# Step sizes and decays in two halves, all decay matrices by GpSimd, and B turned ahead of the next projections in the first scan step

**Profile.** The page is one execution under the profiler, slowest core; times in us unless marked ns, Lnnn a source line. Parts: engine busy times, 40 slices in busy tenths (PEclk is TensorE's granted clock), DMA queues, the critical chain, the costliest instruction groups (busy, mean ns, idle before and its releaser), DMA issues. The chain is left out here.

```text
span 350.5 us, 8086 instructions
## 1 busy us (share of the span) xinstructions
PE 306.2 (87%) x2360; PEld 251.9 (72%) x2360; DVE 253.8 (72%) x588; ACT 182.0 (52%) x451; POOL 225.5 (64%) x204
## 2 busy tenths in 40 slices
PE   0686886989999999998979898999999999999970
PEld 0442322566776767866868898999999999999970
DVE  7918992499999999999774565766676666766630
ACT  2764578755857568575133444444444444444430
POOL 7760734760767677676701776768686868688684
PEclk9999899699999999999989999999999999999995
DMA  7999110421414235052231344434343444445340
GB/s 223 255 380 406 57 36 23 114 64 43 102 50 138 54 110 123 33 135 74 64 92 33 38 63 55 63 52 68 51 68 47 68 61 54 64 53 68 50 45 3
DMA packets 44646, 31.37 MB, mean 90 GB/s; under 512 B 6629, under 2 KB 41293, under 8 KB 44621
## 3 DMA queue, kind: packets, MB, share of 16 engines
q0 software_dynamic: 13568, 13.26, 20.4%
q1 hardware_dynamic: 28877, 16.77, 18.4%
q10 hardware_dynamic: 2176, 1.05, 1.1%
HBM read 13.59 MB, written 15.84 MB: 84 GB/s over the span
## 5 line engine op out<-in xcount | busy, mean ns | idle before, releaser
L525 POOL DMA_INDIRECT out<-work x71 | 116.1, 1636 | 41.5 <-issue 19.9
L1299 PE MATMUL bank<-work 128*128 128x128 f32 x852 | 117.1, 278 | 1.2 <-DVE work L923 0.8
L1299 PEld LDWEIGHTS bank<-work 128*128 128x128 f32 x852 | 108.2, 195 | 1.8 <-DVE work L923 1.0
L494 POOL DMA_INDIRECT sorted_rows<-rows,dest x64 | 68.9, 1076 | 24.0 <-issue 18.4
L1324 PE MATMUL bank<-xnT,work 128*128 128x128 f32 x426 | 59.3, 275 | 0.5 <-ACT work L721 0.5
L1053 DVE TENSOR_TENSOR work<-bank,work 128x384 f32<-128x384 f32 x71 | 39.5, 556 | 25.4 <-PE bank L1299 24.7
L721 ACT ACTIVATE work<-bank,work 128x128 f32<-128x128 f32 x71 | 26.1, 367 | 60.0 <-PE bank L1324 60.0
L1324 PEld LDWEIGHTS bank<-xnT,work 128*128 128x128 f32 x426 | 53.4, 192 | 0.7 <-issue 0.7
L803 DVE SCALAR_TENSOR_TENSOR work<-work,w_conv 128x512 f32<-128x512 f32 x72 | 52.4, 768 | 0.7
L1035 DVE COPY work<-w_exp 128x682 f32 x71 | 38.9, 548 | 15.5 <-issue 15.1
L713 ACT ACTIVATE work<-bank 128x384 f32<-128x384 f32 x71 | 34.8, 490 | 23.5 <-PE bank L1299 23.5
(11 more groups left out here) (156 smaller groups left out, 418.0 us busy)
## 6 DMA issues: line engine op xcount, KB each, us to landing
sorted_rows<-work POOLq DMA_DIRECT2D x9, 520.0 KB, 10.2
work<-sorted_rows SPq DMA_DIRECT2D x71, 65.0 KB, 1.9
work<-ecum_rows SPq DMA_DIRECT2D x16, 128.0 KB, 3.4
work<-work SPq DMA_DIRECT2D x16, 128.0 KB, 2.6
out<-acc SPq DMA_DIRECT2D x16, 128.0 KB, 2.7
w_exp<-in_w1T SPq DMA_DIRECT2D x1, 1364.0 KB
w_exp<-in_w2T SPq DMA_DIRECT2D x1, 1364.0 KB
out<-work POOLq DMA_INDIRECT x71, 3.3
```

What stands on the lines that cost most here:

```text
L494: gp.indirect_dma_start(out=sorted_rows, out_offset=bass.IndirectOffsetOnAxis(ap=dest[:, s, r:r + 1], axis=0), in_=rows[:, r, :], in_offse ...
L525: gp.indirect_dma_start(out=token_rows, out_offset=bass.IndirectOffsetOnAxis(ap=xin[w][:, D + 1:D + 2].bitcast(U32), axis=0), in_=yo[w], i ...
L1299: t = pe.matmul(to[:, P * k:P * k + P], weights[:, P * k:P * k + P], x, start=True, stop=True)
```

**Timings so far.**

- time, median of 3: 352.1 us (351.46 to 352.44)
- the profiled execution: 352.26 us, span 350.5 us, mean granted clock 0.97
- PE busy: 306.2 us (87%)
- DVE busy: 253.8 us (72%)
- ACT busy: 182.0 us (52%)
- POOL busy: 225.5 us (64%)

**Task.**

```python
x = L0_attn_u
xn = _layernorm(x)
# mamba: two heads of 128, state of 64
dt = softplus(zxbcdt[..., D_INNER + CONV_DIM:] + dt_bias)
xBC = silu(conv1d(xBC) + conv_b)            # x, B, C
state = state * exp(dt * A) + dt * x B^T;   y = C state + D x
mamba = rmsnorm(y * silu(z)) * norm_w @ out_proj_w.T
# experts: the two largest of 8 logits, softmax over the two
h = silu(xt @ w1[e].T) * (xt @ w2[e].T);    expert_out = h @ w3[e].T
out = x + mamba + sum over the two of route * expert_out
```

**Change tried.** Logits, dt and a are computed for the first 16 tiles and then for the last 16, and the logit rows of the first half go to PE and ScalarE before the last groups are normalized. GpSimd makes the decay matrices of all eight groups, those of groups 0 to 3 from the first half. PE and ScalarE weave the 16 decay sums and their exponentials with the projections of group 0. In the first scan step, ScalarE scales x before it takes silu of z, and PE turns B and multiplies it with C before the projections of group 1 (they stood ahead). Of the 64 scatters GpSimd issues 15 in the first step and 2 + 5 in the others, where 14 and 2 + 6 stood; a bank of PSUM changes hands.

```diff
         DECAYS = [(i, h) for i in range(QUADS) for h in range(HEADS)]
-        BY_SCALAR = [3, 6]
-        BY_GPSIMD = [i for i in range(QUADS) if i not in BY_SCALAR]
         FILLS = LIST // FILL
-        decay_bank = [bank[4], bank[7]]
+        decay_bank = [bank[4], bank[6]]
+
+        def half(t, k):
+
+            return t[:, HALF * Q * k:HALF * Q * (k + 1)]
...
-            def make_aU(k):
-
-                i = BY_GPSIMD[k]
-                if k >= 2:
-                    gp.wait_ge(p_D, HEADS * (BY_GPSIMD[k - 2] + 1))
-                gp.wait_ge(r_a, 1)
+            def make_aU(i):
+
+                gp.wait_ge(r_a, i // HALF + 1)
+                if i >= 2:
+                    gp.wait_ge(p_D, HEADS * (i - 1))
                 for h in range(HEADS):
-                    t = gp.affine_select(out=aU_v[k % 2][:, W * h:W * h + W].rearrange("p (m t) -> p m t", m=Q),
+                    t = gp.affine_select(out=aU_v[i % 2][:, W * h:W * h + W].rearrange("p (m t) -> p m t", m=Q),
                                          in_=quad(a_all, i)[:, :, h].unsqueeze(2).to_broadcast([P, Q, P]),
                                          compare_op=ALU.is_ge, fill=0.0, base=0, pattern=[[0, Q], [1, P]],
                                          channel_multiplier=-1)
                 t.then_inc(g_aU, 1)
 
-            for k in range(len(BY_GPSIMD)):
-                make_aU(k)
+            for i in range(QUADS):
+                make_aU(i)
 
...
             for i in range(1, QUADS + 2):
                 if i == 1:
                     take_over_b(gp)
-                scatter(2 if i > 1 else 14)
+                scatter(2 if i > 1 else 15)
                 if i >= 2:
                     gp.wait_ge(v_ms, i - 1)
                     if i >= 4:
                         gp.wait_ge(v_out, i - 3)
                     gp.tensor_tensor(rms[i % 2], ms[i % 2], neg_half[:, :], ALU.pow).then_inc(g_rms, 1)
-                    scatter(6)
+                    scatter(5)
             assert not all_rows
...
                     copy_xnT(i - 1)
+                if i == HALF + 1:
+                    copy_logit_rows(0)
+
+            def exp_dt(k):
+
+                act.wait_ge(r_abs, k + 1)
+                act.activation(half(sp_[3], k), half(sp_[2], k), ACT.Exp, scale=-1.0).then_inc(r_exp, 1)
+
+            act.wait_ge(wts, 128)
+            act.activation(exp_a[:, :], a_log[:, :], ACT.Exp).then_inc(r_na, 1)
+            exp_dt(0)
             copy_xnT(QUADS - 1)
-            copy_logit_rows(0)
             copy_logit_rows(1)
...
-            act.wait_ge(wts, 128)
-            act.activation(exp_a[:, :], a_log[:, :], ACT.Exp).then_inc(r_na, 1)
-            act.wait_ge(r_abs, 1)
-            act.activation(sp_[3], sp_[2], ACT.Exp, scale=-1.0).then_inc(r_exp, 1)
-            evac_pre(0, 0, range(CT))
-            act.wait_ge(r_cum, 1)
             C2 = TILES * HEADS
-            act.activation(ecum.rearrange("p r h -> p (r h)"), bank[3][:, 0:C2], ACT.Exp).then_inc(r_ecum, 1)
-            act.activation(w_end[:, :, :].rearrange("p r h -> p (r h)"), bank[3][:, C2:2 * C2], ACT.Exp)
-            for h in range(HEADS):
-                t = act.activation(e_tot[DS * h:DS * h + DS, :],
-                                   bank[3][DS * h:DS * h + DS, 2 * C2 + h:3 * C2:HEADS], ACT.Exp)
-            t.then_inc(r_tot, 1)
-
-            def make_aU(k):
-
-                i = BY_SCALAR[k]
-                act.wait_ge(r_a, 1)
-                act.wait_ge(c_done, 12 + BATCH)
-                for h in range(HEADS):
-                    for m in range(Q):
-                        t = act.activation(aU_a[k][:, W * h + P * m:W * h + P * m + P], upper[:, :], ACT.Copy,
-                                           scale=a_all[:, Q * i + m, h:h + 1])
-                t.then_inc(s_aU, 1)
 
             def exp_decay(n):
 
                 act.wait_ge(p_D, n + 1)
                 act.activation(decay[:, W * n:W * n + W], decay_bank[n % 2][:, :], ACT.Exp).then_inc(s_ed, 1)
-
-            exp_decay(0)
-            exp_decay(1)
-            make_aU(0)
-            act.wait_ge(r_ecT, 1)
-            act.activation(ecT[0:C2, :], bank[2][0:C2, 0:P], ACT.Copy).then_inc(r_ecS, 1)
-            for n in (2, 3, 4, 5):
-                exp_decay(n)
-            act.wait_ge(r_d, 1)
-            act.activation(ex_top, tn[2], ACT.Exp).then_inc(r_ex, 1)
-            exp_decay(6)
-            exp_decay(7)
-            make_aU(1)
-            for n in range(8, len(DECAYS)):
-                exp_decay(n)
-            silu_conv(0, 0)
-            for h in range(HEADS):
-                silu_z(0, 0, h)
-            for h in range(HEADS):
-                f_ = act.activation(w_out[:, h, :], w_out[:, h, :], ACT.Copy, scale=w_norm[:, h:h + 1])
-            f_.then_inc(r_wo, 1)
...
+            exp_dt(1)
+            exp_decay(0)
+            exp_decay(1)
+            evac_pre(0, 0, (0,))
+            exp_decay(2)
+            evac_pre(0, 0, (1,))
+            exp_decay(3)
+            exp_decay(4)
+            evac_pre(0, 0, (2,))
+            exp_decay(5)
+            act.wait_ge(r_cum, 1)
+            act.activation(ecum.rearrange("p r h -> p (r h)"), bank[3][:, 0:C2], ACT.Exp).then_inc(r_ecum, 1)
+            act.activation(w_end[:, :, :].rearrange("p r h -> p (r h)"), bank[3][:, C2:2 * C2], ACT.Exp)
+            for h in range(HEADS):
+                t = act.activation(e_tot[DS * h:DS * h + DS, :],
+                                   bank[3][DS * h:DS * h + DS, 2 * C2 + h:3 * C2:HEADS], ACT.Exp)
+            t.then_inc(r_tot, 1)
+            for n in (6, 7, 8):
+                exp_decay(n)
+            act.wait_ge(r_ecT, 1)
+            act.activation(ecT[0:C2, :], bank[2][0:C2, 0:P], ACT.Copy).then_inc(r_ecS, 1)
+            for n in (9, 10, 11):
+                exp_decay(n)
+            act.wait_ge(r_d, 1)
+            act.activation(ex_top, tn[2], ACT.Exp).then_inc(r_ex, 1)
+            for n in range(12, len(DECAYS)):
+                exp_decay(n)
+            silu_conv(0, 0)
+            scaled_x(0, 0)
+            for h in range(HEADS):
+                silu_z(0, 0, h)
+            for h in range(HEADS):
+                f_ = act.activation(w_out[:, h, :], w_out[:, h, :], ACT.Copy, scale=w_norm[:, h:h + 1])
+            f_.then_inc(r_wo, 1)
+
...
             def scan(g, w):
                 i = 2 * g + w
                 q, r = i - 1, i - 2
                 has_q = from_(i, 1) and before(i, QUADS + 1)
                 has_i = before(i, QUADS)
 
-                if has_q:
+                if has_q and from_(i, 2):
                     scaled_x(q, 1 - w)
                 if has_i:
                     evac_pre(g, w, (0,))
...
             ve_.wait_ge(c_done, 12 + BATCH)
-            for k in range(2):
+            ve_.wait_ge(wts, 128)
+            logits = lg[:, :, 0:E]
+            HT = HALF * Q
+
+            def wide2(t):
+                return t.unsqueeze(1).to_broadcast([P, HT, HEADS])
+
+            def copy_logits(k):
                 ve_.wait_ge(l_cols, k + 1)
-                ve_.tensor_copy(lg[:, HALF * Q * k:HALF * Q * (k + 1), :].rearrange("p (g m) n -> p g m n", m=Q),
+                ve_.tensor_copy(half(lg, k).rearrange("p (g m) n -> p g m n", m=Q),
                                 bank[6 + k][:, :].rearrange("p (m g n) -> p g m n", m=Q, n=LG)[:, :, :, 0:NL]
                                 ).then_inc(r_lg, 1)
-            ve_.wait_ge(r_lg, 2)
-            logits = lg[:, :, 0:E]
-
-            def wide2(t):
-                return t.unsqueeze(1).to_broadcast([P, TILES, HEADS])
-
-            x, relu, mag, e, den, s_, s2, poly = sp_
-            ve_.wait_ge(wts, 128)
-            link(ve_.tensor_tensor(x, lg[:, :, E:NL], wide2(b_dt[:, :]), ALU.add))
-            link(ve_.tensor_scalar(relu, x, 0.0, None, ALU.max))
-            ve_.scalar_tensor_tensor(out=mag, in0=relu, scalar=2.0, in1=x,
-                                     op0=ALU.mult, op1=ALU.subtract).then_inc(r_abs, 1)
-
-            def softplus_to_decays():
-
-                ve_.wait_ge(r_exp, 1)
+                ve_.wait_ge(r_lg, k + 1)
+
+            def dt_magnitude(k):
+                x, relu, mag = (half(t, k) for t in sp_[0:3])
+                link(ve_.tensor_tensor(x, half(lg, k)[:, :, E:NL], wide2(b_dt[:, :]), ALU.add))
+                link(ve_.tensor_scalar(relu, x, 0.0, None, ALU.max))
+                ve_.scalar_tensor_tensor(out=mag, in0=relu, scalar=2.0, in1=x,
+                                         op0=ALU.mult, op1=ALU.subtract).then_inc(r_abs, 1)
+
+            def softplus_to_decays(k):
+
+                x, relu, mag, e, den, s_, s2, poly = (half(t, k) for t in sp_)
+                ve_.wait_ge(r_exp, k + 1)
                 link(ve_.tensor_scalar(den, e, 2.0, None, ALU.add))
                 link(ve_.reciprocal(x, den))
                 link(ve_.tensor_tensor(s_, e, x, ALU.mult))
...
```

(194 more changed lines are left out.)

**Forecast.** Two waits were taken to matter: VectorE's for the turned B at the scan's start, and the experts' for the last scatter. Sum: 352.1 + 2.7 - 1.2 = 353.6 us, range 350.0 to 356.6; slower 0.49, faster 0.27, same 0.24.

**After the run.** New time over old: 1.0108, so slower.

The changed kernel took 356.75 us (median of 14 runs) against 352.28 us before (14 runs): a ratio of 1.0108, 95% interval 1.0077 to 1.0139. It is slower, by about 1%. The ratio is that of the mean times, without the one run of the changed kernel (358.57 us) that fell in the slower state. The profiled execution has a span of 355.6 us against 350.5 us, and a mean granted clock of 0.972.

What follows compares the result with a forecast made beforehand.

Steps and rivals of the forecast that it cites:

- The opening starts the scan about 5 us earlier: Before the scan: decay exponentials end at about 51.5 us instead of 57.26 us, so the scan starts about 5 us earlier.
- It reaches the last looped step whole: End of the scan: the full 5 us is taken off the last looped step's mean square, 172.41 us before.
- the sum: List loading: 172.4 - 5 + 0.3 + 8.1 + 1.3 = 177.1 us, 2.7 us later than before.
- Power, five scatters and landing take 9.7 us behind it: After the last looped mean square: 0.3 us, then 8.1 us from power start to fifth scatter's end, then 1.3 us.
- The last gate off the experts' path gives back 1.2 us: Start of the experts: VectorE's last gate no longer delays the first expert blocks, returning about 1.2 us.
- B in front (turned and multiplied with C ahead of the next projections) is worth little, a later start of the taps by 0.8 us: First scan step: taps start about 10.5 us behind the last exponential, 9.7 us before, as their projection moved behind B-C.

**Why the forecast of a small loss was right, and what it mis-sized.**

The main cause of the loss: GpSimd's 64 scatters, which put the token rows into the experts' list, were dealt as 15 and then 2 + 5 a scan step (two ahead of the step's power, five behind it) in place of 14 and 2 + 6. That leaves five of them behind the last looped step's power, which waits for that step's mean square; the experts' list can't be loaded before all have landed. With only the old dealing put back the changed kernel took 348.27 us in place of 356.75 us; with only the new dealing the kernel before took 358.54 us in place of 352.04 us (ratio 1.0211, 1.0135 to 1.0288); with two left behind in place of five the changed kernel took 352.69 us. The rest of the change, without the new dealing, is a gain: 0.9876 (0.9845 to 0.9906) of the time before.

- *The opening starts the scan about 5 us earlier.* The direction is right; the size isn't shown. The last exponential ended at 50.52 us where 51.5 was estimated, and the first mean square of the scan came at 81.92 us in place of 88.07 us, 6.15 us earlier. But the profile before was a late one: with only the new dealing, which leaves all ahead of the scan as it was, that mean square came at 83.84 us, and in two other traces of the changed opening at 82.92 and 84.20 us. In time, the changed kernel with the old dealing is 3.8 us faster than the kernel before (348.27 against 352.04 us).
- *It reaches the last looped step whole.* Not quite: the lead between the two profiles was 6.24 us at the sixth mean square and 4.64 us at the seventh. The step between them took 12.09 us before, at a granted clock of 1.00, and 13.69 us after, at 0.88. By luck these two errors nearly cancel: the mean square stood at 167.77 us where the sum had it at 167.4 us.
- *Power, five scatters and landing take 9.7 us behind it.* This mechanism decided the result, and was a little under-sized: 10.83 us. The power started 0.25 us behind the mean square, the fifth scatter ended 9.24 us after that (8.1 in the forecast), and the loads came 1.34 us later (1.33). Two scatters took 1.69 and 1.71 us where an undisturbed one took 0.97 us; VectorE was copying expert weights in the first of these stretches and multiplying two SBUF tiles in the second. The same two took 1.69 and 1.71 us in another trace with this dealing. The Trainium skill, page "SBUF — State Buffer", section "SBUF: two separate sides", describes a DMA issued from GpSimd that is held up by a VectorE copy, as a lock on a port pair that the two engines share. The first of the two agrees in its timing; the second stood beside a multiplication, which that description doesn't name, and no run here took either away.
- *The last gate off the experts' path gives back 1.2 us.* This step failed. From the loads to the end of the span the changed kernel took 177.0 us, against 176.1 us before: 0.9 us more in place of 1.2 us less. The loss doesn't lie right behind the loads, though PE had waited 9.83 us for the list and the granted clock was 0.50 in 176 to 182 us (0.78 before): the first of the 71 adds to the output began 19.11 us behind the loads, where it had been 19.59 us, so 0.5 us came back there. From the first add to the last it took 151.96 us in place of 150.59 us, with the granted clock at 1.00 in 200 to 300 us in both. Other traces of the changed opening with scatters left behind took 150.49 and 150.88 us there, and that of the kernel before with the new dealing 149.78 us; so this loss doesn't follow from the dealing, and its cause stays open.
- *B in front (turned and multiplied with C ahead of the next projections) is worth little, a later start of the taps by 0.8 us.* The taps are the convolution that VectorE does next. The direction was right, the size wrong, because the 9.7 us measured before held matmuls at the lower clock (0.50 to 0.52 in 60 to 66.9 us). At full clock the taps start 9.82 us behind the last exponential with B in front and 8.04 us with B behind: 1.8 us lost. With the old dealing and B behind the kernel took 344.45 us, 0.9775 (0.9717 to 0.9833) of the time before, 3.8 us less than with B in front. With the changed dealing, B behind gave 356.29 us in four runs that spread from 353.8 to 359.0 us, so what the order costs there stays open.

Sum: 353.6 us were forecast, 1.5 us of loss; the medians differ by 4.5 us, and 356.75 us lies just above the upper end of the range in microseconds (350.0 to 356.6), while the ratio of 1.0108 lies inside it (356.6 is 1.0128 of the 352.1 us that the sum started from). So the sign was right and the loss three times as large. Between the two profiled executions (352.26 and 357.31 us) the list was loaded 4.16 us later where 2.7 were forecast, and 0.9 us more was spent behind the loads where 1.2 were to come back. The sign follows from carrying the sum to the wait that ends last before the experts, and not only through the stage that the change rebuilt.

**What to carry to other kernels.**

When one engine deals out a fixed number of small jobs over the steps of a loop, count what is left behind the last step's wait: that remainder is added to the path of whoever waits for all of them. Here three scatters fewer behind it were worth 4.1 us (352.69 against 356.75 us). A faster stage in the middle is worth what reaches the next joint wait: a lead of 6 us between the two profiles stood up to the sixth mean square of the scan and was gone at the loads. When work is brought forward, look at what it pushes back on the same engines: B came early, and the projection that VectorE needed next came late.

**What the runs showed of the hardware that was not expected.**

The half clock is not tied to a place in the program, and one step shows its price. The last looped step, from the sixth mean square to the seventh, has the same 105 matmuls in all seven profiles. It took 12.09 and 12.10 us at a granted clock of 1.00, 13.65 and 13.69 us at 0.87 and 0.88, and 15.24, 15.25 and 15.29 us at 0.78: up to 3.2 us more for the same work, with VectorE busy for 9.85 to 9.99 us each time. The Trainium skill, page "TensorE: Matmul & The Clock Gate", part 1, says of the count of slow matmuls at the start of a kernel that "it's run-variable"; the traces show the same of this step in the middle.

Positions in two single profiles can so differ by 4 us without any cause in the code. The kernel before and its copy with only the scatters dealt anew are the same up to the scan, yet their decays were ready at 34.60 and 33.03 us, their last exponentials ended at 57.26 and 54.06 us, and their first mean squares came at 88.07 and 83.84 us. A part of this goes with the clock (0.66 against 1.00 in 35 to 40 us); up to 35 us it was 1.00 in both, so the first 1.6 us have another cause, which stays open. That is why the verdicts above rest on the times of several runs, and not on positions in two profiles.

VectorE's nine taps of the first group took 8.54 us while GpSimd made decay matrices during 6.28 us from 41.25 us on; in the scan of the kernel before (84 to 142 us), without such company, 36 taps took 25.59 us, which is 6.4 us for nine. GpSimd's operations were longer too, 1.08 us in the median beside the taps and 0.66 us ahead of them. Before, with matrices made in 4.90 us of that time, the nine took 7.80 us. The timing speaks for a price of all eight matrices on GpSimd, paid by VectorE; no run here took the company away.
